# Two-layer transformer kernel: rotation of the score banks over 16 steps, and weight copies issued in 14 steps

**Profile.** One profiled execution on the slowest core, in us unless ns is written; L12 is line 12 of the kernel. 1 busy time (PEld: TensorE's weight loads), 2 busy tenths in 40 slices (PEclk: granted clock), 3 DMA queues, 4 the chain that ended last, 5 costly groups with the idle time before them and its releaser, 6 DMA issues. The chain is left out here.

```text
span 4583.8 us, 107739 instructions
## 1 busy us (share of the span) xinstructions
PE 4338.3 (95%) x36307; PEld 2678.2 (58%) x36307; DVE 3556.6 (78%) x4059; ACT 3062.9 (67%) x5552; POOL 911.3 (20%) x1768
## 2 busy tenths in 40 slices
PE   6599999999999999999999978999988799999999
PEld 5244444444444444444444437888867678888887
DVE  5699999999999999999999976565544655555554
ACT  2188888888888888887888865444455454444444
POOL 5211111211211212111111110000001222222222
PEclk8699999999999999999999989999988899999999
DMA  5410200200202001002112122000010522222222
GB/s 186 97 19 13 30 13 13 31 13 13 31 13 31 13 13 31 13 13 63 43 32 50 33 69 70 28 28 27 14 37 14 182 81 83 86 84 84 88 88 89
DMA packets 237634, 225.10 MB, mean 49 GB/s; under 512 B 129024, under 2 KB 197552, under 8 KB 236096
## 3 DMA queue, kind: packets, MB, share of 16 engines
q1 hardware_dynamic: 195840, 142.47, 12.8%
q0 software_dynamic: 41344, 76.61, 5.5%
HBM read 174.67 MB, written 60.36 MB: 51 GB/s over the span
## 5 line engine op out<-in xcount | busy, mean ns | idle before, releaser
L824 DVE TENSOR_REDUCE PM<-A 128x2 f32<-128x1024 f32 x2092 | 2456.2, 1221 | 112.9 <-PE A L713 79.8
L801 ACT ACTIVATE PR<-SB 128x512 f32<-128x512 f32 x4100 | 2121.2, 602 | 361.2 <-PE SB L726 349.5
L746 PE MATMUL PV<-PR,VH 128*32 128x256 f32 x16384 | 1292.6, 386 | 1.5 <-issue 1.5
L713 PE MATMUL A<-QST,KA 48*128 48x512 f32 x4184 | 1192.1, 475 | 59.8 <-DMA QF<-QFD 34.2
L746 PEld LDWEIGHTS PV<-PR,VH 128*32 128x32 f32 x16384 | 432.1, 110 | 553.4 <-issue 367.1
L713 PEld LDWEIGHTS A<-QST,KA 48*128 48x128 f32 x4184 | 426.1, 186 | 518.8 <-issue 412.7
L726 PE MATMUL SB<-KST,QST 50*128 50x512 f32 x3075 | 686.0, 410 | 0.1
L726 PEld LDWEIGHTS SB<-KST,QST 50*128 50x128 f32 x3075 | 386.1, 186 | 205.9 <-ACT PR L801 202.9
L734 PE MATMUL SB<-KF,QF 99*32 99x512 bf16 x4100 | 414.5, 384 | 6.3 <-issue 4.1
L2066 DVE TENSOR_TENSOR m_h_lo<-m_h,m_h_hi 128x512 fp32r<-128x512 f32 x320 | 221.4, 692 | 251.0 <-ACT m_h_hi L1974 251.0
L1974 ACT CAST m_h_hi<-m_h 128x512 fp32r<-128x512 f32 x320 | 187.9, 587 | 259.0 <-DVE m_h L2063 257.0
(11 more groups left out here) (278 smaller groups left out, 5677.6 us busy)
## 6 DMA issues: line engine op xcount, KB each, us to landing
m_shares<-CW POOLq DMA_DIRECT2D x512, 128.0 KB, 2.9
QST<-QS SPq DMA_DIRECT2D x54, 256.0 KB, 8.8
KST<-KS SPq DMA_DIRECT2D x402, 32.0 KB, 1.8
QS<-parts SPq DMA_DIRECT2D x16, 512.0 KB, 5.1
KS<-parts SPq DMA_DIRECT2D x16, 512.0 KB, 5.0
m_x<-X SPq DMA_DIRECT2D x16, 512.0 KB, 4.0
moe_w_lo<-W SPq DMA_DIRECT2D x16, 512.0 KB, 10.1
KF<-KFD SPq DMA_DIRECT2D x402, 16.0 KB, 1.8
```

What stands on the lines that cost most here:

```text
L713: return nc.tensor.matmul(A[:, u % 2 * 2 + e, :], keys, QST[rows, slot, j * TB:(j + 1) * TB], start=True, stop=True)
L746: mm = nc.tensor.matmul(PV[at:at + 2 * HD, 0:HB], VH[:, slot, e, c, :], PR[:, (2 * c + e) % P_SLOTS, b * HB:(b + 1) * HB], start=(c == 0), ...
L801: nc.scalar.activation(PR[:, v % P_SLOTS, :], SB[:, s_bank(v), :], ACT.Exp, scale=SCALE).then_inc(s_free, 1)
L824: nc.vector.tensor_reduce(PM[:, par, :, i, j:j + 1], A[:, u % 2 * 2:u % 2 * 2 + 2, :], AX.X, ALU.max).then_inc(a_free, 1)
```

**Old kernel.**

- time, median of 3 runs (lowest to highest): 4578.8 us (4578.25 to 4579.61)
- profiled execution: its own time: 4585.69 us
- profiled execution: span: 4583.8 us
- mean granted clock of TensorE: 0.968
- busy TensorE, VectorE, ScalarE (share of the span): 4338.3 us (95%), 3556.6 us (78%), 3062.9 us (67%)
- VectorE, maxima of A (L824), 2092 reductions: 2456.2 us busy, 112.9 us idle before them
- ScalarE, exponentials (L801), 4100: 2121.2 us busy, 361.2 us idle before them

**Computes.**

```python
q = _split_heads(x @ Wq.T + bq)
k = _split_heads(x @ Wk.T + bk)
v = _split_heads(x @ Wv.T + bv)
scores = jnp.einsum('hbnd,hbmd->hbnm', k, q) * SCALE
attn = jax.nn.softmax(scores, axis=-1)
out = jnp.einsum('hbnm,hbmd->hbnd', attn, v)
...
x = x + _L0_attn_ref(_layernorm(x, axis=-1), ...)
x = x + _L0_ffn_ref(...)
x = x + _L1_attn_ref(...)
x = x + _L1_ffn_ref(...)
```

**Patch.** Before, the bank depends on the score's number v within its step: 0, 1, 2, 0, then 0, 1, 2, 0, 1, 2, ... up to score 63 in bank 2. So score 4 takes the bank of score 3 in every step. After, the scores are numbered through 16 steps (1024 scores), and the one repeat comes at score 4 of the first of the 16. The function that finds the score before in the same bank, whose exponential is waited for, follows the new numbering. The copies of weights and constants are issued in the first 14 of the last 16 steps, with a stride of 14 instead of 16.

```diff
-def s_bank(v):
-    return (v if v < 4 else v + 2) % S_BANKS
-def s_before(v):
-    for w in range(v - 1, v - EXPS, -1):
-        if s_bank(w % EXPS) == s_bank(v):
-            return w
+ROUND = 2 * NB * EXPS
+def s_bank(step, v):
+    n = (step * EXPS + v) % ROUND
+    return (n if n < 4 else n + 2) % S_BANKS
+def s_before(step, v):
+    return next(w for w in range(v - 1, v - 9, -1) if s_bank(step, w) == s_bank(step, v))
...
-                        for dst, src in early[hp * NB + nb::2 * NB]:
+                        for dst, src in early[hp * NB + nb::2 * NB - 2] if hp * NB + nb < 2 * NB - 2 else ():
                             sp.dma_start(dst, src, allow_slow_non_contiguous=True).then_inc(ahead_moved, 16)
...
-                def unit_s(t, c, e, nb, slot):
+                def unit_s(t, place, c, e, nb, slot):
                     v = 2 * c + e
                     rows = slice(e * HALF, e * HALF + ROWS)
-                    pe.wait_ge(s_free, count(t * EXPS + (s_before(v) + 1 + S_BANKS)))
-                    nc.tensor.matmul(SB[:, s_bank(v), :], QST[rows, slot, c * P:(c + 1) * P],
+                    pe.wait_ge(s_free, count(t * EXPS + (s_before(place, v) + 1 + S_BANKS)))
+                    nc.tensor.matmul(SB[:, s_bank(place, v), :], QST[rows, slot, c * P:(c + 1) * P],
                                      KST[rows, nb % K_SLOTS, :], start=True, stop=True).then_inc(s_done, 1)
...
-                def exp(t, v):
+                def exp(t, place, v):
...
-                    nc.scalar.activation(PR[:, v % P_SLOTS, :], SB[:, s_bank(v), :], ACT.Exp,
+                    nc.scalar.activation(PR[:, v % P_SLOTS, :], SB[:, s_bank(place, v), :], ACT.Exp,
```

More of the change, by code:

```diff
@@ L720, in units_a, with unit_fine @@
                     unit_a(u, 1 - first, nb, slot).then_inc(a_done, 1)
-                def unit_s(t, c, e, nb, slot):
+                def unit_s(t, place, c, e, nb, slot):
                     v = 2 * c + e
                     rows = slice(e * HALF, e * HALF + ROWS)
-                    pe.wait_ge(s_free, count(t * EXPS + (s_before(v) + 1 + S_BANKS)))
-                    nc.tensor.matmul(SB[:, s_bank(v), :], QST[rows, slot, c * P:(c + 1) * P],
+                    pe.wait_ge(s_free, count(t * EXPS + (s_before(place, v) + 1 + S_BANKS)))
+                    nc.tensor.matmul(SB[:, s_bank(place, v), :], QST[rows, slot, c * P:(c + 1) * P],
                                      KST[rows, nb % K_SLOTS, :], start=True, stop=True).then_inc(s_done, 1)
-                def unit_fine(t, c, nb, slot):
+                def unit_fine(t, place, c, nb, slot):
                     v = 2 * c + 1
-                    pe.wait_ge(s_free, count(t * EXPS + (s_before(v) + 1 + S_BANKS)))
+                    pe.wait_ge(s_free, count(t * EXPS + (s_before(place, v) + 1 + S_BANKS)))
                     for r in range(4):
                         at = c // 2 * P + r * 2 * HD
-                        mm = nc.tensor.matmul(SB[r * 2 * HD:(r + 1) * 2 * HD, s_bank(v), :],
+                        mm = nc.tensor.matmul(SB[r * 2 * HD:(r + 1) * 2 * HD, s_bank(place, v), :],
                                               QF[0:FINE_ROWS, slot, at:at + 2 * HD],
@@ L761, in step @@
                                 pe.wait_ge(q_loaded[1 - hp], count((two + (hp + 1) // 2 + 1) * Q_LOAD))
-                        s_t, s_nb, s_slot = t, nb, hp
+                        s_t, place, s_nb, s_slot = t, hp * NB + nb, nb, hp
                         if q >= MC:
-                            s_t, s_nb, s_slot = t + 1, (nb + 1) % NB, 1 - hp if nb == NB - 1 else hp
+                            s_t, place, s_nb, s_slot = t + 1, place + 1, (nb + 1) % NB, 1 - hp if nb == NB - 1 else hp
                         if q == MC:
@@ L768, in step @@
                         units_a(t + ahead, u, a_nb, a_slot)
-                        unit_s(s_t, q % MC, 0, s_nb, s_slot)
-                        unit_s(s_t, q % MC, 1, s_nb, s_slot)
-                        unit_s(s_t, q % MC + 1, 0, s_nb, s_slot)
+                        unit_s(s_t, place, q % MC, 0, s_nb, s_slot)
+                        unit_s(s_t, place, q % MC, 1, s_nb, s_slot)
+                        unit_s(s_t, place, q % MC + 1, 0, s_nb, s_slot)
                         units_a(t + ahead, u + 1, a_nb, a_slot)
@@ L775, in step @@
                         values(t, q - 2, hp)
-                        unit_fine(s_t, q % MC + 1, s_nb, s_slot)
+                        unit_fine(s_t, place, q % MC + 1, s_nb, s_slot)
                         values(t, q - 1, hp)
@@ L787, in _ @@
                 units_a(1, LEAD, 1, 0)
-                unit_s(0, 0, 0, 0, 0)
-                unit_s(0, 0, 1, 0, 0)
-                unit_s(0, 1, 0, 0, 0)
+                unit_s(0, 0, 0, 0, 0, 0)
+                unit_s(0, 0, 0, 1, 0, 0)
+                unit_s(0, 0, 1, 0, 0, 0)
                 units_a(1, LEAD + 1, 1, 0)
-                unit_fine(0, 1, 0, 0)
+                unit_fine(0, 0, 1, 0, 0)
                 in_steps(pe, step)
@@ L806, in step @@
                     for v in range(4, EXPS):
-                        exp(t, v)
+                        exp(t, hp * NB + nb, v)
                     for v in range(4):
-                        exp(t + 1, v)
+                        exp(t + 1, hp * NB + nb + 1, v)
                     act.wait_ge(p_free, count((t + 1) * MC + P_AHEAD))
@@ L815, in _ @@
                 for v in range(4):
-                    exp(0, v)
+                    exp(0, 0, v)
                 in_steps(act, step)
```

**Outcome.** New time over old: 0.9962, so close to no change.

The changed kernel took 4564.56 us (median of 6 runs, 4560.86 to 4569.15) against 4581.19 us before (6 runs, 4578.25 to 4583.95): ratio 0.9962, 95% interval 0.9951 to 0.9972, or 13 to 22 us less. The profiled execution took 4565.11 us, with a span of 4563.5 us and a mean granted clock of 0.970.

The account below looks back on a forecast made before the run. The prediction took VectorE's maximum reductions to set the pace. Closing a 0.22 us gap in 60 of 64 steps gave 13.2 us, with 0 for the weight copies: 4578.8 - 13 = about 4566 us, range 4561 to 4577.

Parts of the forecast that it names:

- 60 x 0.22 = 13 us: Steps of attention: 60 of 64 lose the repeated bank, each closing VectorE's 0.22 us gap; 13.2 us less.
- VectorE sets the pace.: Where the change acts: VectorE's maximum reductions over A run without a gap, 1.19 us each, 2.38 us per pass.
- TensorE is delayed by 0.32 us, more than the gap.: Second pair of A matmuls at the repeat: 0.32 us late, more than VectorE's 0.22 us gap, which should close fully.
- No score waits for a later event than it did, and ScalarE's copy fits.: Score 6 waits for score 3's exponential, as score 4 did; the 0.40 us output-sum copy barely fits ScalarE's roughly 0.35 us idle.
- The weight copies are worth nothing.: Late weight copies: nobody waits for them before the phase ends; counted as 0, at most 1 us gained.
- The clock as a way to be slower.: Attention: TensorE waits less, its granted clock is lowered; one per cent costs up to 25 us, about 4591 us; slower 0.06.

**Why the prediction was right, and where a step of it was not.**

**The main cause.** Before, score 4 of every step went into the PSUM bank of score 3, a repeat, and TensorE had to wait until ScalarE had taken the exponential of score 3. The rotation removes this wait in 60 of 64 steps. Each cost 0.22 us. The ordinary steps became 0.215 us shorter (57 of the 64, leaving out seven with irregular stalls: 2198.2 to 2185.9 us), and the gap of 0.22 us that VectorE had in every step is gone. 60 x 0.22 = 13 us was forecast; measured were 16.6 us, with an interval of 13 to 22 us. With the rotation alone, the copies left as they were, the kernel took 13.2 us less than before. In the other direction the price holds too: a kernel with four repeats in every step, 192 more than before, took 42.6 us more, 0.22 us each.

**"VectorE sets the pace."** Half right. It does in every second step, where its loop ends: with VectorE's reductions an eighth shorter, the extra 0.31 us of those steps vanished. In the other steps TensorE's own chain is just as long: a step took 38.40 us in the kernel before and 38.2 us in the changed one, each with full and with short reductions alike. So the path that the change shortened was TensorE's as much as VectorE's. The sum was not hurt, because the repeat costs about the same 0.21 to 0.22 us on either engine's account. The two paces are so close that VectorE's gap shows all that a repeat adds to TensorE's chain; the prediction did not know that.

**"TensorE is delayed by 0.32 us, more than the gap."** Right within the pass, too large for the pace. The 0.32 us was read between the two pairs of matmuls of A in one pass. TensorE makes up 0.1 us of it before the next pass: in the kernel before, the pass at the repeat was 2.58 us long (1000.85 to 1003.43) against 2.39 us for the mean of an ordinary one. Even with VectorE given slack, a repeat lengthened the step by 0.21 us (38.19 to 38.40), not by 0.32 us. The 0.22 us gap was the right term to multiply; the 0.32 us was only used as a bound, so the forecast stood.

**"No score waits for a later event than it did, and ScalarE's copy fits."** Right. The exponentials follow the copy without idle time, and with the repeat put into the middle of the step, away from the copy, the kernel took 4581.6 us, the time of before, so the copy has no part in the repeat's cost.

**"The weight copies are worth nothing."** Nothing was seen: with only the copies moved the kernel took 4579.5 us, ratio 0.9996 (0.9987 to 1.0005), which leaves room for a few us. From the last block maximum to the first load of the next stage both kernels need the same (33.3 us before, 33.2 us after).

**The clock as a way to be slower.** It had no room: the granted clock was 1.00 in 1000 to 1400, 1600 to 2000 and 2150 to 2550 us, before and after. The lower mean of 0.968 comes from elsewhere: from other stages, and from a few us behind an end of the 16-step loop (0.58 over 4 us, below).

**The 3.4 us that the sum lacks** (16.6 - 13.2) are not shown to be an effect. The rotation alone gave 13.2 us, the changed kernel run once more 14.2 us, and the interval of each holds both 13 and 16.6 us. The seven irregular steps, most at the end of the 16-step loop or at a change of heads, vary by several us from one profile to the next with no pattern by kernel (step 48: 47.8 us before, 44.2 us after, 43.9 us in a second profile of the changed kernel, 45.8 us with the copies alone). Part of the difference of the medians can be that spread.

**What to carry to other kernels.**

A buffer ring whose phase is reset in every unrolled step makes one use wait for the one just before; let the phase run on over the whole loop body, and if a repeat must stay, put it where the wait for the previous user is shortest (0.22 us at the head of a pass here, 0.93 us one score later). Price a stall by what the next pass shows, not by the delay inside its own pass. Before unrolling further, look at what the jump back costs: on VectorE a body of 8 steps in place of 2 turned an idle time of 0.3 us at the loop's end into one of 3 us, and a step that had taken 38.5 us into one of 42.4 us or more.

**What the runs showed of the hardware that was not expected.**

The end of VectorE's loop leaves VectorE idle for about 0.29 us when the body holds 2 or 4 steps and for 2.97 us when it holds 8, with 45 more packets on the instruction queue. TensorE's loop of 16 steps has a like stall, and a shorter one 22 us later, both gone when the steps are written out. Timeline of the changed kernel at the two places:

```profile
841.28 0.19 PEld L715 LDWEIGHTS A<-QST,KA 48*128 48x128 f32 x2 [3.61 <-issue]
841.29 0.50 PE L715 MATMUL A<-QST,KA 48*128 48x512 f32 x2 [3.13 <-issue]
...
841.84 2.50 DVE L826 TENSOR_REDUCE PM<-A 128x2 f32<-128x1024 f32 x2 [3.26 <-PE A L715]
...
863.07 0.40 PE L736 MATMUL SB<-KF,QF 99*32 99x512 bf16 x4 [1.77 <-issue]
```

The Trainium skill, "Runtime: NRT & Kernel Launch", section "Instruction fetch mechanics", says that an engine holds a window of two pages of instructions, filled in sequence, and that a taken branch to a place outside it waits for a fetch. The traces agree: VectorE's stall appears as its body grows from 4 steps to 8, and TensorE's goes when the jump goes. That the second stall, which lies within the body, is a fetch too is not shown. The same section names this as a reason for full unrolling; here writing the steps out removed the stalls, and the kernel was still 7 us slower, with passes 0.03 us longer.

The idle 3 us has an echo. The windows of the changed kernel; the columns are the stretch and its length, then busy time and count of TensorE's matmuls, its weight loads, VectorE, ScalarE and GpSimd, then the granted clock, DMA share and GB/s:

```profile
838.00:841.00 3.00, 0.16 (x4) 0.00 (x0) 0.57 (x1) 0.77 (x3) 1.41 (x3) 1.00 0.17 49
841.00:845.00 4.00, 3.71 (x27) 1.83 (x27) 2.45 (x2) 2.02 (x4) 2.50 (x6) 0.58 0.25 59
845.00:849.00 4.00, 4.00 (x42) 1.95 (x42) 3.25 (x3) 2.88 (x7) 0.00 (x0) 0.99 1.25 177
```

After TensorE had done next to nothing for 3 us its granted clock was 0.58 over the following 4 us, close to the lower level of 1.2 GHz, then 0.99. VectorE's waits in this step show what it adds up to: 3.26 us at the jump, 1.42 us in the stretch of the low clock and 1.94 us at the second stall, 6.6 us in all, which is the difference between this step (44.84 us) and an ordinary one of 38.2 us. After VectorE's longer loop end, where TensorE had idled for 2.56 us, the clock was as low as 0.50 over 4 us.
